# Ahead of a state-space scan: another order of loads, part of the first block's arguments and tanh inside the scan, dt turned in the decay bank, and fewer constant products at the end

### What is the reference?

```python
dt = soft_clamp(softplus(x @ Wdt.T + bdt), 0.001, 0.1, 0.5)      # (B, L, D)
Bp, C = x @ WB.T, x @ WC.T                                       # (B, L, N)
A  = -exp(soft_clamp(A_log, -5.0, 5.0, 0.5))                     # (D, N)
dA = exp(soft_clamp(dt[..., None] * A, -8.0, 8.0, 0.5))          # soft_clamp is a scaled tanh
dB = dt[..., None] * Bp[:, :, None, :]
def step(h, t):                                                  # h: (B, D, N), 112 steps
    h = dA[:, t] * h + dB[:, t] * x[:, t, :, None]
    h = h * minimum(20 / (sqrt(sum(h * h, (1, 2))) + 1e-8), 1)   # norm of one batch entry
    return h, einsum('bdn,bn->bd', h, C[:, t]) + Dp * x[:, t]
x = layernorm(x + scan(x))                                       # the decoder and the cell follow
```

### What was edited?

Loads: the last columns of x (blocks 4 to 6) are loaded after the constants and block 0's rows of x instead of before; the rows of x come in three parts instead of two; zeroing the second B image now follows a wait for v_rows of block 0, and all that block 1 stores and loads follows that. The load of b_wide for block 0 is issued before all of v's stores. Work: the split of v of block 0 stands behind the projections instead of between them; the arguments and tanh of the last two pairs of steps of block 0 are made inside the scan, the arguments at steps 4 to 7 and the tanh at steps 5 to 8. The turn of dt for block k + 2 uses the upper half of the decay bank of chain 0, ahead of that step's decay turn; in block 0 it stands at steps 9 and 10 instead of 0 and 1. TensorE gets six constant products ahead of the first input product and three ahead of the scan, and seven instead of ten after it.

```diff
 X_COLS = ((0, 1), (1, 2), (2, 4), (4, 7))
-X_ROWS = ((0, 2), (2, 7))
-Z_PAIRS = ((0, 2), (2, 4), (4, 6), (6, 8))
+X_ROWS = ((0, 1), (1, 3), (3, 7))
+Z_PAIRS = ((0, 2), (2, 4), (4, 6))
+LATE = 6
+FIRST_TURN = 9
+LATE_ARGUMENTS = (4, 5, 6, 7)
+LATE_TANH = (5, 6, 7, 8)
 TANH_COUNT = (3, 1) * 8
...
             def zero_image(i):
-                sp.dma_start(b_image[i].rearrange("j n -> (j n)").rearrange("(p n) -> p n", p=P), v_rows[:, 0, :])\
+                sp.wait_ge(zeroed, i + 1)
+                sp.dma_start(b_image[i].rearrange("j n -> (j n)").rearrange("(p n) -> p n", p=P), v_rows[:, i, :])\
                     .then_inc(b_zeroed[i], 16)
...
             sp.dma_start(bdt[:, 0:D], a["L0_attn_bdt"].unsqueeze(0).broadcast_to([P, D])).then_inc(bdt_in, 16)
-            for i in range(1, len(X_COLS)):
-                load_x_cols(i)
+            load_x_cols(1)
+            load_x_cols(2)
             sp.dma_start(a_exp[:, :, :], a["L0_attn_A_log"].rearrange("(h p) n -> p h n", p=P)).then_inc(param_in[0], 16)
-            sp.wait_ge(zeroed, 1)
             zero_image(0)
...
             load_x_rows(0)
+            load_x_cols(3)
+            load_x_rows(1)
             for q in range(3):
                 store_b(0, q)
-            zero_image(1)
-            for c in range(CH):
-                store_v(0, 0, c)
             load_b(0)
-            for q in range(1, 3):
+            for q in range(3):
                 for c in range(CH):
                     store_v(0, q, c)
-            for i in range(2):
-                sp.wait_ge(b_zeroed[i], 16)
+            sp.wait_ge(b_zeroed[0], 16)
             load_v(0)
-            load_x_rows(1)
+            sp.wait_ge(v_loaded[0], 16)
+            zero_image(1)
+            load_x_rows(2)
             for q in range(3):
...
                     store_v(1, q, c)
+            sp.wait_ge(b_zeroed[1], 16)
             load_v(1)
...
                 store_c(k)
-            g.wait_ge(x_rows_in[0], 16)
             for T in range(L):
...
                 if s in (12, 13):
-                    if k == 2:
-                        g.wait_ge(x_rows_in[1], 16)
+                    for i, (k0, _) in enumerate(X_ROWS):
+                        if k == k0:
+                            g.wait_ge(x_rows_in[i], 16)
                     skip_rows(k, s - 12)
...
                 part = ring[:, 0, Z_PAIRS[i][0]:Z_PAIRS[i][1]].rearrange("p u h c n e -> p (u h c n e)")
+                act.activation(part, part, ACT.Tanh).then_inc(first_tanh, 1)
+            def late_tanh(i):
+                u, hf = divmod(i, DH)
+                u += LATE
+                act.wait_ge(arguments_done, DH * u + hf + 1)
+                part = ring[:, 0, u, hf].rearrange("p c n e -> p (c n e)")
                 act.activation(part, part, ACT.Tanh).then_inc(first_tanh, 1)
...
                 if k == 0:
-                    act.wait_ge(first_tanh, [s < 2 * u1 for _, u1 in Z_PAIRS].index(True) + 1)
+                    early = len(Z_PAIRS)
+                    act.wait_ge(first_tanh, [s < 2 * u1 for _, u1 in Z_PAIRS].index(True) + 1 if s < 2 * LATE
+                                else early + DH * (s // 2 - LATE + 1))
                 if k and s == 0:
...
             first_block_tanh(2)
-            first_block_tanh(3)
             act.wait_ge(a_scaled, 3)
...
                     decay_tanh(m, i)
+                if T in LATE_TANH:
+                    late_tanh(LATE_TANH.index(T))
                 if T % 2 and T + 3 < L:
...
+            def keep_busy(n, bank):
+                for _ in range(n):
+                    pe.matmul(bank[:, D:2 * D], ident, const[:, 0:D], start=True, stop=True)
             pe.wait_ge(proj_w_in, 16)
...
                     if j == 6:
-                        project_c(0)
                         pe.wait_ge(const_in, 16)
...
                             turn_rows(0, c, norm_ps[c])
+                        project_c(0)
             project_c(1)
...
                 turn_decay(1, c)
+            keep_busy(6, input_ps[0])
             for c in range(CH):
                 input_product(0, c)
-            pe.wait_ge(pool_set, 3)
             pe.wait_ge(c_copied, 4)
             pe.wait_ge(dt_cols_done, 4)
+            keep_busy(3, norm_ps[1])
+            pe.wait_ge(pool_set, 3)
             for T in range(L):
...
                         pe.wait_ge(decayed_done[c], T + 2)
+                        turned = s - (FIRST_TURN if k == 0 else 0)
+                        if c == 0 and turned in (0, 1) and k + 2 < BLOCKS:
+                            pe.wait_ge(dt_tanh, 2 if k == 0 else 3)
+                            pe.wait_ge(dt_cols_done, CH * (k + 2) + turned)
+                            turn_rows(k + 2, turned, decay_ps[0][:, D:2 * D])
                         if s == 2 and k:
...
                     output_product(T, c)
-                if s in (0, 1) and k + 2 < BLOCKS:
-                    pe.wait_ge(dt_tanh, 2 if k == 0 else 3)
-                    pe.wait_ge(clamped_done[0], T + 1)
-                    pe.wait_ge(dt_cols_done, CH * (k + 2) + s)
-                    turn_rows(k + 2, s, norm_ps[0][:, D:2 * D])
             for c in range(CH):
...
             pe.wait_ge(h_done[0], L)
-            for _ in range(10):
+            for _ in range(7):
                 pe.matmul(input_ps[0][:, 0:D], ident, const[:, 0:D], start=True, stop=True)
...
                     dve.wait_ge(dt_tanh, k + 1)
-                    dve.wait_ge(x_rows_in[0], 16)
+                    dve.wait_ge(x_rows_in[k], 16)
                     dve.scalar_tensor_tensor(out=rest, in0=dt_rows[:, k], scalar=DT_C / (2 * DT_R),
...
                     dve.wait_ge(dt_tanh, 3)
+                    if k == X_ROWS[2][0]:
+                        dve.wait_ge(x_rows_in[2], 16)
                     dve.wait_ge(v_split[2], CH * (k - 2) + c + 1)
...
+            def argument(u, hf):
+                dve.tensor_tensor(ring[:, 0, u, hf].rearrange("p c (b n) e -> p (c b) n e", n=N),
+                                  dt_cols[:, 0, hf].rearrange("p c (b u e) -> p (c b) u e", u=TB // 2, e=2)[:, :, u]
+                                  .unsqueeze(2).broadcast_to([P, B, N, 2]),
+                                  a_arg[:, hf, :].unsqueeze(1).unsqueeze(3).broadcast_to([P, B, N, 2]), ALU.mult)\
+                    .then_inc(arguments_done, 1)
             def arguments(i):
                 for u in range(*Z_PAIRS[i]):
                     for hf in range(DH):
-                        dve.tensor_tensor(ring[:, 0, u, hf].rearrange("p c (b n) e -> p (c b) n e", n=N),
-                                          dt_cols[:, 0, hf].rearrange("p c (b u e) -> p (c b) u e", u=TB // 2, e=2)[:, :, u]
-                                          .unsqueeze(2).broadcast_to([P, B, N, 2]),
-                                          a_arg[:, hf, :].unsqueeze(1).unsqueeze(3).broadcast_to([P, B, N, 2]), ALU.mult)\
-                            .then_inc(arguments_done, 1)
+                        argument(u, hf)
...
             dve.memset(v_rows[:, 0, :], 0.0).then_inc(zeroed, 1)
+            dve.memset(v_rows[:, 1, :], 0.0).then_inc(zeroed, 1)
             dve.memset(tanh_bias[:, :], -DT_C * 0.5 / (DT_R + 1e-8)).then_inc(start_set, 1)
...
                     arguments(0)
-                if j == 7:
-                    copy_c(0)
                 if j == 9:
                     limit(3, 5)
-                if 9 <= j < TILES - 1:
-                    split_v(0, j - 9)
+                    copy_c(0)
             limit(5, 7)
-            for part in range(4, 5):
+            for part in range(5):
                 split_v(0, part)
...
                 copy_c(q)
+            arguments(2)
+            for c in range(CH):
+                take_columns(1, c, y_ps[c][:, 0:D])
             for part in range(4):
                 split_b(part, CH, TILES)
-            arguments(2)
-            for part in range(2):
+            for part in range(5):
                 split_v(1, part)
-            for c in range(CH):
-                take_columns(1, c, y_ps[c][:, 0:D])
-            for part in range(2, 5):
-                split_v(1, part)
-            arguments(3)
...
                 state(T, 1)
+                turned = s - 1 - (FIRST_TURN if k == 0 else 0)
+                if turned in (0, 1) and k + 2 < BLOCKS:
+                    dve.wait_ge(decay_turned[0], T + 1)
+                    take_columns(k + 2, turned, decay_ps[0][:, D:2 * D])
                 if s == 3 and k:
...
                     make_v(2, s // 3)
+                if T in LATE_ARGUMENTS:
+                    argument(*[(u, hf) for u in range(LATE, TB // 2) for hf in range(DH)][LATE_ARGUMENTS.index(T)])
                 if s in (13, 14) and k + 3 < BLOCKS:
...
                 clamp_norm(T, 0)
-                if s in (1, 2) and k + 2 < BLOCKS:
-                    take_columns(k + 2, s - 1, norm_ps[0][:, D:2 * D])
                 if s == 3 and k:
...
```

### Where does the old version spend its time?

How to read it: one execution, slowest core, us unless ns; L and a number is a source line. 1 busy time by engine, 2 the same in 40 slices (tenths; PEclk the granted TensorE clock), 3 DMA queues, 4 the chain that set the end, 5 groups by cost and what they waited for, 6 DMA issues and landing times. The chain is left out here.

```text
span 637.8 us, 11074 instructions
## 1 busy us (share of the span) xinstructions
PE 599.6 (94%) x3616; PEld 490.6 (77%) x3616; DVE 421.7 (66%) x1363; ACT 384.4 (60%) x1056; POOL 232.6 (36%) x409
## 2 busy tenths in 40 slices
PE   7739999999999999999989999999999999999995
PEld 4327777777777777777677877989989898999984
DVE  4977888888888888888746665546363646341436
ACT  4688999999999999966323432232424242303235
POOL 2226666666666665554502221303011121210003
PEclk9959999999999999999999999999999999999998
DMA  7678270532707248062233303020311000000003
GB/s 264 171 192 205 70 137 2 148 71 78 144 1 180 40 128 219 14 190 69 67 113 120 100 33 113 21 92 1 112 42 56 2 1 2 1 2 0 1 1 116
DMA packets 52369, 52.88 MB, mean 83 GB/s; under 512 B 17320, under 2 KB 48808, under 8 KB 49768
## 3 DMA queue, kind: packets, MB, share of 16 engines
q1 hardware_dynamic: 51880, 51.80, 30.0%
q0 software_dynamic: 400, 0.36, 0.4%
q10 hardware_dynamic: 32, 0.02, 0.0%
HBM read 38.42 MB, written 13.68 MB: 82 GB/s over the span
## 5 line engine op out<-in xcount | busy, mean ns | idle before, releaser
L321 POOL TENSOR_TENSOR scale<-clamped,minus_half 128x1 f32<-128x1 f32 x224 | 119.8, 549 | 115.1 <-DVE clamped L733 114.8
L723 DVE SCALAR_TENSOR_TENSOR x_cols<-decayed,scale,input_ps 128x256 f32<-128x256 f32 x224 | 107.4, 480 | 28.6 <-POOL scale L321 18.7
L552 PE MATMUL y_ps<-x_cols,turned_c 128*128 128x256 f32 x448 | 116.3, 382 | 0.0
L544 PEld LDWEIGHTS norm_ps<-sumsq,const 128*128 128x128 f32 x448 | 68.3, 190 | 56.2 <-ACT x_cols L463 49.1
L1073 POOL TENSOR_TENSOR ln_rstd<-ln_var,minus_half_b 112x2 f32<-112x2 f32 x32 | 26.1, 815 | 216.9 <-DVE ln_var L1619 216.9
L463 ACT ACTIVATE x_cols<-x_cols 128x256 f32<-128x256 f32 x224 | 92.3, 412 | 21.0 <-DVE x_cols L723 20.5
L449 ACT ACTIVATE ring<-dt_cols,a_bias,a_scale 128x256 f32<-128x256 f32 x192 | 104.9, 599 | 0.0
L729 DVE TENSOR_TENSOR decayed<-x_cols,decay_ps 128x256 f32<-128x256 f32 x222 | 92.1, 415 | 0.5 <-issue 0.5
L531 PE MATMUL decay_ps<-const,ring 128*128 128x128 f32 x444 | 89.6, 317 | 1.0 <-DVE decayed L729 0.4
L544 PE MATMUL norm_ps<-sumsq,const 128*128 128x1 f32 x448 | 83.3, 255 | 4.2 <-ACT x_cols L463 2.8
L552 PEld LDWEIGHTS y_ps<-x_cols,turned_c 128*128 128x128 f32 x448 | 78.0, 194 | 5.9
(11 more groups left out here) (203 smaller groups left out, 869.8 us busy)
## 6 DMA issues: line engine op xcount, KB each, us to landing
b_wide<-b_image SPq DMA_DIRECT2D x7, 1024.0 KB, 11.8
v_rows<-v_pieces SPq DMA_DIRECT2D x7, 1024.0 KB, 7.7
ring<-in_ctxT SPq DMA_DIRECT2D x8, 750.0 KB
ring<-in_ctx SPq DMA_DIRECT2D x8, 750.0 KB
v_pieces<-v_all SPq DMA_DIRECT2D x28, 192.0 KB, 2.9
b_image<-v_rows SPq DMA_DIRECT2D x2, 1024.0 KB, 7.1
w<-in_L_xattn_w SPq DMA_DIRECT2D x2, 1024.0 KB, 6.7
gate_w<-in_gateT SPq DMA_DIRECT2D x1, 2048.0 KB, 7.7
```

The lines of the kernel that those rows point to most:

```text
L321: g.tensor_tensor(scale[c][:, k % 2, s:s + 1], clamped[c][:, :], minus_half[:, 0:1], ALU.pow)\
L544: pe.matmul(norm_ps[c][:, 0:1], block_ones, sumsq[c][:, :], start=True, stop=True).then_inc(normsq_done[c], 1)
L552: pe.matmul(y_ps[c][:, k % 2 * D:(k % 2 + 1) * D], turned_c[:, c, s * P:(s + 1) * P], h[c][T % 2], start=(s == 0), stop=(s == TB - 1)).the ...
L723: dve.scalar_tensor_tensor(out=h[c][T % 2], in0=decayed[c][:, :], scalar=last, in1=input_ps[c][:, 0:D], op0=ALU.mult, op1=ALU.add).then_in ...
```

### What were the times without the change?

| | before |
|---|---|
| time, median of 3 runs | 640.08 us (637.43 to 640.41) |
| profiled execution | 639.56 us, span 637.8 us |
| mean granted TensorE clock | 0.981 of full speed |
| busy share of the span | TensorE 94%, VectorE 66%, ScalarE 60%, GpSimd 36% |
| first state of the scan (VectorE, L723) starts at | 43.31 us |

### Faster or slower?

Faster: a run takes 0.89% less time than it did.

| | before | changed |
|---|---|---|
| time, median of 6 runs each | 638.89 us (637.33 to 641.82) | 632.93 us (632.28 to 634.09) |
| ratio, with its 95% interval | | 0.9911 (0.9891 to 0.9932) |
| profiled execution, span | 637.8 us | 631.0 us |
| first square of the scan | 44.83 us | 40.25 us |
| last square of the scan | 313.35 us | 306.97 us |

A forecast was written before the change was run, and what follows sets the result against it. The prediction took the v_rows transfer to bound the start and ScalarE the scan. Its terms, -4.8 - 1.7 + 2.1 - 0.8 - 0.5 = -5.7 us, led to a forecast of 634.2 us, 8 times in 10 between 630.8 and 638.0.

The forecast's parts named there:

- what bounds the start: Ahead of the scan: TensorE idles 6.65 us for v_rows; an earlier load and less VectorE and ScalarE work give -4.8 us.
- The transfer: Queue before v_rows: second zero image (1 MB) and 0.26 MB of x's rows leave, 6.6 us of transfer, part overlapped before.
- The first steps: Scan steps 0 to 3: moving the turn of dt and filling TensorE bring back some 1.7 us of 2.4.
- The tanh in the scan: Inside the scan: four tanh of 128x512 on the full ScalarE cost about 0.5 us each, +2.1 us.
- The turn of dt: Four later blocks: the turn in the decay bank may save 0.2 us in each, -0.8 us.
- Fewer products at the end: After the scan: fewer constant products save up to 0.5 us, running beside the last block's norm.
- Block 1: Block 1's transfers start some 4 us later, but their queue has time to spare before step 15 at about 83 us.
- The rival: Ahead of the scan: v's six stores end no earlier, start unchanged, tanh inside makes 642 us; no chance of its own.
- The five terms: Start -4.8, first steps -1.7, tanh in scan +2.1, turn in later blocks -0.8, fewer end products -0.5: -5.7 us.

### Why was the prediction right, and where its steps were off?

The forecast was 634.2 us (630.8 to 638.0), faster. The measured time was 632.93 us against 638.89 us, ratio 0.9911 (0.9891 to 0.9932).

**The main cause.** The scan starts 4.58 us earlier, because the change shortens two chains that ended within about 1 us of each other. One is the transfer of v_rows, the rows of v that the first input product needs. The other is the last arguments on VectorE, then their tanh, then four decay tanhs on ScalarE, shortened by moving arguments and tanh of four steps into the scan. The new order of loads alone is not enough: put into the kernel before by itself, it let the input product run at 36.94 us instead of 42.90 us, yet the first square came at 44.62 us instead of 44.83 us and the ratio was 0.9996 (0.9979 to 1.0013). The changed kernel with the old loads had its first square at 45.41 us instead of 40.25 us and took 639.28 us; with the arguments and tanh ahead of the scan again it had it at 46.36 us and took 637.37 us. Both parts together, in the kernel before, brought it to 40.95 us. Of the 4.58 us, 2.08 us are paid back in the scan for the moved tanh, so this part nets 2.5 us of the 6.7 us by which the traces differ. The rest is 2.20 us in the first four steps, most of it a full instead of a half TensorE clock, 1.69 us from another place for the turn of dt, and 0.35 us at the end.

**The step that failed: what bounds the start.** The prediction opened with the wait for the transfer, 6.65 us of idle TensorE, as the thing that the kernel waits for. It did name the arguments and the tanh, but as a delay of 1.5 us behind the first state. The run with the loads alone shows them as a full bound of their own, and the later one: with the data 5.96 us earlier the first square moved by 0.21 us. The size came out right (4.8 us forecast, 4.58 us measured) because the change treats both.

**The transfer: earlier, but not for the reason given.** The prediction took 1.26 MB out of the queue ahead of v_rows, the second zero image and 0.26 MB of x's rows. Of x's rows the changed kernel loads 768 KB ahead of v_rows where the kernel before loaded 512 KB, so 0.26 MB more. The zero image was issued at 17.39 us and landed 4.0 us later, long before v_rows was issued at 34.47 us. What held that issue was the queue's wait of 5.8 us for the stores of v's pieces to land: the 1 MB load of b_wide, issued at 24.45 us, ran beside them. With b_wide issued at 17.72 us that wait was 2.9 us, and in the changed kernel with the old order, b_wide at 26.8 us, it was 6.2 us. No run moves b_wide and the zero image apart, so the trace and not a run points to b_wide. The load of v_rows itself took 7.4 us from issue to landing instead of 8.3 us. The new place for the split of v took some of the gain back: the first store of v's pieces was issued at 25.53 us and the input product ran at 39.43 us in the changed kernel, against 23.2 us and 36.94 us with the new loads alone.

**The first steps: right mechanism, too small.** Forecast -1.7 us from step 0 to step 4, measured -2.20 us. Without the nine constant products these steps took 11.13 us instead of 9.58 us, so the clock is 1.55 us of it. The granted clock was 0.50 in the run that left the products out, where TensorE had been busy 1.39 us of the 7 us before, and 1.00 in the changed kernel. The Trainium skill, "TensorE: Matmul & The Clock Gate", Part 1, says that the throttled clock is the default and that activity releases it. These two traces agree with it. The rest is mostly the turn of dt, which no longer stands in steps 0 and 1: moved out with the half clock kept, it left them at 10.98 us instead of 11.78 us.

**The tanh in the scan: right.** Forecast +2.1 us, measured +2.08 us between the squares of steps 4 and 10. ScalarE is busy 11.01 us of 11.17 there, so each of the four tanhs is paid in full, about 0.52 us.

**The turn of dt: right direction, forecast at half its size.** Forecast -0.8 us over the later blocks, measured -1.69 us from step 10 to step 96. Steps 16 to 96, in which the four later blocks turn dt, took 192.60 us before and 191.09 us after; with the turn behind the output products and in the norm bank again they took 192.65 us. The forecast took 0.2 us for a block where it is 0.4 us: in the old place the turn stands in front of the norm product of the next step, which is on the loop from one state to the next. Place and bank were moved together in every run, so that the place and not the bank did it is read from TensorE's order and not shown by itself.

**Fewer products at the end: right direction.** Forecast up to -0.5 us, measured -0.35 us. Before, ten products took 6.25 us from 316.71 us, and the decoder's first product came 1.53 us after their end; with seven, which took 5.38 us, it came 1.53 us after their end too, so they were the last work before it in both. Both numbers hold a stretch at the half clock, and it covered more of the seven. In the three traces where the seven ran at full clock they took 3.27 us, and the decoder began 9.68 or 9.69 us after the last square instead of 10.79 us; in the three traces with ten products it was 11.14 to 12.07 us.

**Block 1 was not late.** The prediction had its transfers start some 4 us later with time to spare. The zero image began at 39.31 us behind the new wait, the first store of B for block 1 at 44.15 us instead of 35.76 us, and block 1's v_rows were issued at 60.66 us instead of 57.62 us. Step 16 came at 80.35 us with no gap.

**The rival did not come.** It held that the six stores of v's pieces, made in one go, would end no earlier and the scan start where it did. Their issue did end no earlier, at 28.86 us against 28.58 us, but they landed sooner, and the load of v_rows was issued at 31.87 us instead of 34.47 us.

**The sum.** The five terms give -5.7 us, and 640.08 us less 5.7 us is 634.4 us, 0.2 us above the number forecast. In the traces the same terms add up to -6.7 us: the start and the end gave 0.22 and 0.15 us less than forecast, the first steps and the turn 0.50 and 0.89 us more.

### What carries over to other kernels?

When an engine waits long for a transfer, look at what the other engines finish about that time before pricing a faster transfer: here 5.96 us of earlier data gave 0.21 us until the arithmetic that ended beside it was moved as well. To make a transfer earlier, look at what runs beside its predecessors and not only at what stands in front of it: here small stores took 6.8 to 7.6 us to land beside a 1 MB load, and 2.6 to 3.1 us without it. Work moved out of a start onto the full engine of a loop is paid there in full (2.08 us here), so the move gains only if the start shrinks by more, as it did here, because three operations in a row (arguments, tanh, tanh) had hung on it. Work on an engine that is part of a loop's feedback path is better placed behind the instruction that closes the loop; here that was most likely worth 0.4 us for each pair of turns. Filling the idle TensorE to raise its clock paid only where the useful work followed at once: the same nine products saved 1.55 us here, and where a late transfer or late arithmetic followed them the first four steps took 10.90 and 10.85 us, against 11.13 us without them and 9.58 us in the changed kernel.

### What did the runs show of the hardware beyond that?

- The half clock lasted about 17 us in the kernel before (33.4 to 50.5 us) and in the run without constant products (30.1 to 47.2 us), and the scan's first steps fell into it. Though TensorE was busy 5.96 us of 7 from 40 to 47 us in the latter, the clock stayed at 0.50 all that time.
- Near the end of the scan or just behind it TensorE falls to the half clock for 3.4 to 6.8 us in seven of the eight traces, beginning at 308 us in the earliest case and at 320 us in the latest. In the changed kernel it is in the scan's last products and the constant products behind it, where TensorE was busy 2.00 us of 2:

```profile
309.00:311.00 2.00, 2.00 (x9) 1.70 (x8) 0.16 (x1) 0.00 (x0) 0.98 (x3) 0.50 0.00 0
```

  With the turn back in the norm bank, the products at the end ran at full clock and the decoder's start mostly at the half clock:

```profile
310.00:316.00 6.00, 5.27 (x26) 4.30 (x26) 2.65 (x12) 0.69 (x4) 2.43 (x5) 1.00 0.14 29
...
320.00:326.00 6.00, 6.00 (x34) 6.00 (x33) 1.68 (x9) 1.69 (x7) 0.00 (x0) 0.55 0.36 79
```

  That kernel won 1.10 us between the last square and the decoder's first product by it (9.69 us instead of 10.79 us), and lost 2.10 us behind it: from the decoder's first product to the end the changed kernel took 631.0 - 317.76 = 313.24 us and that one 634.7 - 319.36 = 315.34 us. So of the 3.7 us between the two spans about 1.0 us is the place of the half clock; 0.58 us is there at the first square, and 2.09 us is the turn in the scan. What decides where the clock falls is left open.
